# Spreading the value rows over the key partitions: by TensorE products into PSUM, or by transfers from DRAM into SBUF

**Profile.** How to read it: one execution, slowest core, us unless ns; L and a number is a source line. 1 busy time by engine, 2 the same in 40 slices (tenths; PEclk the granted TensorE clock), 3 DMA queues, 4 the chain that set the end, 5 groups by cost and what they waited for, 6 DMA issues and landing times.

```text
span 902.7 us, 17575 instructions
## 1 busy us (share of the span) xinstructions
PE 755.1 (84%) x4476; PEld 613.8 (68%) x4477; DVE 714.7 (79%) x1556; ACT 394.0 (44%) x871; POOL 538.0 (60%) x577
## 2 busy tenths in 40 slices
PE   4789995999999999999999877776788667766664
PEld 2568985999999999999999644443444434443332
DVE  7888993656566656655655699999999999999996
ACT  3444123445454545545454414344444444444422
POOL 2223984444444444344434288888877888878886
PEclk9675556999999999999999999999888998999997
DMA  6851001232333223223212200111111111111112
GB/s 174 243 170 43 1 0 58 58 68 73 55 90 69 65 58 90 84 46 92 59 47 83 57 26 21 47 47 48 47 38 35 38 46 46 46 44 44 46 44 61
DMA packets 72439, 56.63 MB, mean 63 GB/s; under 512 B 8208, under 2 KB 63648, under 8 KB 72416
## 3 DMA queue, kind: packets, MB, share of 16 engines
q1 hardware_dynamic: 63584, 38.27, 14.5%
q0 software_dynamic: 8832, 18.11, 8.7%
HBM read 36.68 MB, written 19.66 MB: 62 GB/s over the span
## 4 chain that ended last, share of the span: by engine, by line
PE 50%; DVE 33%; issue 10%; POOL 2%; DMA 2%; DVEq 1%; SPq 1%; ACT 1%; POOLq 0%; ACTq 0%
DVE state L1071 19%; PE psum L1281 14%; PE psum L1139 9%; PE psum L1140 9%; PE psum L1141 9%; DVE kv L1058 4%; PE psum L1241 3%; PE psum L1200 3%; DVE attn L1046 3%; PE psum L1261 2%; DVE bn_o L1033 1%; POOL y L594 1%; DVE q_state L1079 1%; DVE k_n L1025 1%; DMA x_rows<-in_x 1%
## 5 line engine op out<-in xcount | busy, mean ns | idle before, releaser
L1338 PE MATMUL psum<-q_state,collect 128*128 128x512 f32 x256 | 149.3, 668 | 92.6 <-DVE q_state L1079 88.1
L979 DVE SCALAR_TENSOR_TENSOR hidden<-psum,b_s,gated 128x256 f32<-128x256 f32 x288 | 137.5, 481 | 74.3 <-ACT gated L693 73.5
L566 POOL DMA_INDIRECT slot_rows<-xn_dram,tokens_now x148 | 146.1, 987 | 82.6 <-POOL tokens_now L562 58.2
L1071 DVE TENSOR_TENSOR_SCAN state<-decay,kv 128x512 f32<-128x512 f32 x128 | 194.0, 1516 | 0.0
L693 ACT ACTIVATE gated<-psum,b_s 128x256 f32<-128x256 f32 x288 | 136.7, 475 | 123.0 <-PE psum L1141 118.6
L594 POOL DMA_INDIRECT y<-y_dram,slots_now x128 | 160.5, 1254 | 29.4 <-issue 24.7
L1139 PE MATMUL psum<-xs_hi,w_hi 128*128 128x256 f32 x576 | 167.7, 291 | 4.5 <-issue 2.6
L1140 PE MATMUL psum<-xs_lo,w_hi 128*128 128x256 f32 x576 | 164.0, 285 | 0.0
L1141 PE MATMUL psum<-xs_hi,w_lo 128*128 128x256 f32 x576 | 164.0, 285 | 0.0
L1281 PE MATMUL psum<-w_s,hidden 128*128 128x128 f32 x1152 | 140.4, 275 | 0.0
L1281 PEld LDWEIGHTS psum<-w_s,hidden 128*128 128x128 f32 x1152 | 134.3, 192 | 0.0
(11 more groups left out here) (142 smaller groups left out, 1191.2 us busy)
## 6 DMA issues: line engine op xcount, KB each, us to landing
y_dram<-y_rows SPq DMA_DIRECT2D x72, 128.0 KB
w_raw<-in_w SPq DMA_DIRECT2D x20, 256.0 KB, 3.2
x_rows<-in_x SPq DMA_DIRECT2D x16, 256.0 KB, 3.0
xn_dram<-xn_rows SPq DMA_DIRECT2D x16, 256.0 KB, 2.4
x_res<-in_x SPq DMA_DIRECT2D x16, 256.0 KB, 3.6
out_rows<-attn SPq DMA_DIRECT2D x16, 256.0 KB, 2.4
slot_rows<-xn_dram,tokens_now POOLq DMA_INDIRECT x148, 2.6
w_s<-in_w SPq DMA_DIRECT2D x9, 256.0 KB, 2.7
```

The source lines that it names most:

```text
L566: pool.indirect_dma_start(slot_rows[:, h, s], None, xn_dram, bass.IndirectOffsetOnAxis(tokens_now[:, h, s:s + 1], 0)).then_inc(rows_in[h], 16)
L979: dve.scalar_tensor_tensor(out=hidden[:, h, c], in0=h_ps[c], scalar=b0_s[:, bass.ds(HC * e + c, 1)], in1=gated[:, c], op0=add, op1=mul).th ...
L1071: dve.tensor_tensor_scan(state[:, v % 4], decay[:, par], kv[:, v % 2], 0.0, mul, add).then_inc(state_ready, 1)
L1338: pe.matmul(o_ps[par], collect[:, v], q_state[:, v], start=(v == 0), stop=(v == HD - 1)).then_inc(collected, 1)
```

**Old kernel.**

| quantity | value |
|---|---|
| median time of 3 runs | 904.26 us |
| span of the profiled execution | 902.7 us |
| PE (TensorE matmul) busy | 755.1 us, 84% |
| DVE (VectorE) busy | 714.7 us, 79% |
| POOL (GpSimd) busy | 538.0 us, 60% |
| ACT (ScalarE) busy | 394.0 us, 44% |
| DMA over the span | mean 63 GB/s |

**Task.**

```python
q = _silu(x @ Wq.T).reshape(b, n, H, HD)
k = _silu(x @ Wk.T).reshape(b, n, H, HD)
v = _silu(x @ Wv.T).reshape(b, n, H, HD)
f = jax.nn.log_sigmoid(x @ Wf.T)
k = k / max(norm(k), EPS_NORM)
# for every token, per head a state of 8 keys x 8 values
S = exp(f) * S + k[..., :, None] * v[..., None, :]
o = einsum('bhk,bhkv->bhv', q, S)
o = o * sigmoid(x @ Wg1.T @ Wg2.T)
return layernorm(o) * ln_w @ Wo.T
```

**Modification.** The values of a unit are written to DRAM by a transfer that ScalarE starts (`v_dram`). SyncE then starts eight transfers per unit, one for each value column; each reads 16 rows of 2 KB eight times over and writes 128 partitions of `v_wide` (256 KB). The `kv` product takes its first operand from `v_wide` in SBUF in place of a PSUM bank. The spread products, the split of the values into `v_hi` (ScalarE) and `v_lo` (VectorE), the 0/1 matrices, their load and their eight casts on GpSimd are gone. `xy` now shares its buffer with `x_res`, so the load of `x_res` waits for the final sum of the unit before it in that buffer.

```diff
-POOL_CONSTS = 6 + HD
+POOL_CONSTS = 6
...
+    v_dram = nc.dram_tensor("v_dram", [UNITS, D, UNIT], F32, kind="Internal").ap()
...
-        spread = sb("spread", [P, HD, P], F32R)
...
+        v_wide = sb("v_wide", [P, HD, UNIT], to=late)
...
+        xy = x_res
...
             def load_res(u, par):
-                wait(sp, xy_ready, u - 1)
+                wait(sp, sum_ready, u - 1)
                 sp.dma_start(x_res[:, par], one(x_units, u)).then_inc(res_in[par], 16)
...
-            load_res(0, 0)
-            load_res(1, 1)
-            with sp.Fori(0, UNITS // 2 - 1) as i:
-                for par in range(2):
-                    store(2 * i + par, par)
-                    load_res(2 * i + par + 2, par)
+            def load_values(u, v):
+
+                wide = (v_dram[u] if isinstance(u, int) else v_dram[bass.ds(u, 1)].rearrange("u d t -> (u d) t"))
+                rows = wide.rearrange("(h v) t -> v h t", v=HD)[v]
+                wait(sp, kv_ready, HD * (u - 1) + v + 1)
+                sp.dma_start(v_wide[:, v], rows.unsqueeze(1).broadcast_to([H, HD, UNIT])).then_inc(v_in[v], 16)
+
+            def values_of(u):
+                sp.wait_ge(v_out, 16 * u + 16)
+                for v in range(HD):
+                    load_values(u, v)
+
+            def step(u, par, k, first, last):
+                if not last:
+                    values_of(u + 1)
+                if exists(u - 2):
+                    store(u - 2, par)
+                load_res(u, par)
+
+            values_of(0)
+            units_in_steps(sp, step)
...
-            for v in range(HD):
-                pool.tensor_copy(spread[:, v], spread_raw[:, v]).then_inc(pool_consts, 1)
...
+                wait(act, v_out, 16 * u)
...
-                act.activation(v_hi[:, par], v_s[:, par], ACT.Copy).then_inc(v_hi_ready, 1)
+                act.dma_start(one(v_dram, u), v_s[:, par]).then_inc(v_out, 16)
...
-            def low_v(u, par):
-
-                wait(dve, o_ready, u - 1)
-                dve.wait_ge(v_hi_ready, u + 1)
-                dve.tensor_tensor(v_lo[:, par], v_s[:, par], v_hi[:, par].bitcast(F32), sub).then_inc(v_lo_ready, 1)
...
-                dve.wait_ge(spread_done, at + 1)
+                dve.wait_ge(v_in[v], 16 * u + 16)
                 wait(dve, state_ready, at - 1)
-                dve.tensor_tensor(kv[:, v % 2], spread_ps[v], k_n[:, par], mul).then_inc(kv_ready, 1)
+                dve.tensor_tensor(kv[:, v % 2], v_wide[:, v], k_n[:, par], mul).then_inc(kv_ready, 1)
...
-                pe.matmul(spread_ps[v], spread[:, v], v_hi[:, par], start=True, stop=False)
-                pe.matmul(spread_ps[v], spread[:, v], v_lo[:, par], start=False, stop=True
-                          ).then_inc(spread_done, 1)
```

More of the change, by code:

```diff
@@ L63, in build @@
 def build(nc, x, w_proj, wg1, wg2t, wot, ln_w, gate_b, w0, w1, w2, b0, b1, b2,
-          ident_in, below_in, heads_in, spread_in, collect_in, center_in, iota_in, token_in, rank_in, out):
+          ident_in, below_in, heads_in, collect_in, center_in, iota_in, token_in, rank_in, out):
     xn_dram = nc.dram_tensor("xn_dram", [T, D], F32, kind="Internal").ap()
     y_dram = nc.dram_tensor("y_dram", [MAX_BLOCKS * BLOCK, D], F32, kind="Internal").ap()
+    v_dram = nc.dram_tensor("v_dram", [UNITS, D, UNIT], F32, kind="Internal").ap()
     x_units = x.rearrange("(u j p) d -> u p j d", p=P, j=UT)
@@ L86, in build @@
         proj_ps, turn_ps, wo_ps = bank[0], bank[5], bank[6]
-        spread_ps = [bank[1 + v % 3] for v in range(HD)]
         o_ps = [bank[4], bank[7]]
@@ L118, in build @@
         xn_rows = sb("xn_rows", [P, 4, UT, D], to=early)
-        spread_raw = sb("spread_raw", [P, HD, P], to=early)
+        pad_e = sb("pad_e", [P, HD, P], to=early)
         proj_raw = sb("proj_raw", [P, 5, D], to=early)
@@ L207, in build @@
         y2 = sb("y2", [P, 2, UT, D], to=late)
-        xy = sb("xy", [P, 2, UT, D], to=late)
         attn = sb("attn", [P, 2, UT, D], to=late)
@@ L211, in build @@
         v_s = sb("v_s", [P, 2, UNIT], to=late)
-        v_hi = sb("v_hi", [P, 2, UNIT], F32R, to=late)
-        v_lo = sb("v_lo", [P, 2, UNIT], F32R, to=late)
         decay_t = sb("decay_t", [P, UNIT], to=late)
@@ L293, in build @@
         proj_read = sem("proj_read")
-        v_hi_ready = sem("v_hi_ready")
-        v_lo_ready = sem("v_lo_ready")
+        v_out = sem("v_out")
+        v_in = [sem(f"v_in{v}") for v in range(HD)]
         decay_ready = sem("decay_ready")
@@ L300, in build @@
         kn_ready = sem("kn_ready")
-        spread_done = sem("spread_done")
         kv_ready = sem("kv_ready")
@@ L326, in build @@
                        (wot_s, wot), (lnw_s, ln_w), (center, center_in), (heads, heads_in),
-                       (spread_raw, spread_in), (collect, collect_in), (rank_c, rank_in),
+                       (collect, collect_in), (rank_c, rank_in),
                        (iota, iota_in), (token_c, token_in), (below_raw, below_in)]
@@ L1108, in step @@
                         sum_up(u - 2, par)
-                    if v == 3 and not last:
-                        low_v(u + 1, 1 - par)
                     if v == 4 and not first:
@@ L1118, in _ @@
             assert HD - 1 in DVE_V
-            low_v(0, 0)
             norm_keys(0, 0)
@@ L1358, in step @@
                 for v in range(HD):
[L1359 to L1362, removed]
                     if v > 0:
@@ L1382, in _ @@
             turn_norms(0, 0)
-            for v in range(3):
-                spread_v(0, 0, v)
             pe.wait_ge(experts_over, 1)
@@ L1410 @@
     row, col = np.arange(P)[:, None], np.arange(P)[None, :]
-    spread = np.stack([(row == (col // HD) * HD + v) for v in range(HD)], axis=1).astype(f32)
     collect = np.stack([(row // HD == col // HD) & (col % HD == v) for v in range(HD)], axis=1).astype(f32) * f32(0.5)
@@ L1430 @@
         heads_in=(row // HD == np.arange(H)[None, :]).astype(f32),
-        spread_in=spread,
         collect_in=collect,
```

**Outcome.** Run time went up by 2.6%.

The changed kernel takes 928.3 us (median of 4 runs, 925.28 to 929.28) against 905.0 us of the kernel before in the same comparison: 1.026 times as long, 95% interval 1.0242 to 1.0279, or 23.3 us more. The profiled executions span 927.4 and 902.7 us.

What follows compares the result with a forecast made beforehand. VectorE, busy 39.39 of 40 us, was taken to bound the kernel from 512 us; 2.4 less 0.7 is 1.7 us a unit, 27 over the stage, with 3 us lost and 3 regained: 930 us, 80% between 912 and 951.

Steps and rivals of the forecast that it cites:

- the main cause: In the attention stage, kv with both operands in SBUF waits for GpSimd's TENSOR_TENSOR to end, about 2.4 us a unit more.
- the two large terms: Per unit on VectorE: kv's waits behind GpSimd add about 2.4 us, the removed low part gives back 0.7 us.
- the two small ones: About 3 us of exposed transfer latency in the first unit, against about 3 us back from the early stage.
- TensorE's and ScalarE's savings: The spread products leaving TensorE and the cast on ScalarE are worth nothing by themselves.
- The size of the hold: kv's added waits behind GpSimd's instructions: about 0.65 + 0.65 + 0.65 + 0.4, or 2.4 us a unit.
- The four collisions: Four of GpSimd's six instructions a unit have kv under them: xy, and q_state of v 0, 2 and, partly, 4.
- The low part of the values: Leaves VectorE: 0.73 us a unit, 11.7 us over 16 units; if only this counts, about 895 us.
- The transfers: 2 MB a unit, over 8 us before first use: land in time, save about 3 us exposed in the first unit.
- The early stage: Gives about 3 us back with its casts and load.

**Why the prediction was right, and which of its terms were off.**

The measured time, 928.3 us, lies 1.7 us from the forecast of 930, and the main cause is the forecast one. That the two come so close is partly luck: the two large terms were both too large and opposite in sign, and the two small ones, 3 us each way, cancelled in the sum.

**The main cause: kv lost its PSUM operand and is now held by GpSimd.** The change moved kv's first operand from PSUM to SBUF, and with that kv no longer runs while GpSimd executes a TENSOR_TENSOR. The mean kv went from 0.68 to 1.08 us. Three runs isolate it. With the keys moved to PSUM, so that kv again had one operand there and everything else of the change stayed, the kernel took 901.8 us. With kv alone reading both operands from SBUF in the kernel before, without any transfer of values, it took 934.7 us against 904.3. With GpSimd's four query products of a unit cut to 16 columns, the changed kernel took 882.3 us, and the kv products and the final sum that had stood beside them fell from 1.75 to 0.70 us. The page SBUF — State Buffer of the Trainium skill states the rule in its section "SBUF: two separate sides": VectorE and GpSimd share one pair of ports, held exclusively for a whole instruction, and a VectorE instruction with two SBUF inputs needs it against a GpSimd instruction that reads SBUF. By that rule, the traces agree: kv begun at 741.12 ends at 742.87, 0.55 us after GpSimd's product ends at 742.32, while a kv with one operand in PSUM takes 0.65 to 0.69 us wherever it stands.

**VectorE bounds the stage, so TensorE's and ScalarE's savings are worth nothing.** Right: VectorE is busy 39.4 us of 40 after as before. Moving only kv's operand, with the spread products left on TensorE, gave the same kv and scan times as the full change.

**The size of the hold, predicted 2.4 us a unit: a little too large.** With only kv's operand moved, a unit took 25.91 us in the mean of eight against 23.93, so 1.98, and the kernel 30.4 us more, not 38. The four collisions were the ones named: kv beside the addition of the input's rows and beside the first three of GpSimd's query products. In the same eight units those kv products grew from about 0.68 to 1.51, 1.75, 1.77 and 0.95 us, and the scans behind them fell from 1.43, 1.69, 1.71 and 1.22 to 1.21. So the first three collisions add 0.6 us each, where 0.65 was forecast, and the fourth 0.27 in place of 0.4.

**The low part of the values, predicted to give back 0.7 us a unit, 11.7 in all: mis-sized, in proportion the larger error.** Taken out of the kernel before alone it gave 1.4 us (ratio 0.9988, 0.9976 to 1.0001), and a unit shrank by 0.11 us. In that kernel GpSimd's addition of the experts' rows and a query product behind it met the final sum, which took 3.34 us in place of 1.75, while the last scan fell from 2.60 to 1.21. The GpSimd instructions that start indirect transfers took 1.46 us in place of 1.23, and GpSimd's queue was nearly without idle time besides its issues (11 us of 335). So VectorE's holds moved rather than went. In the changed kernel GpSimd has room again (it idles 67 us of 335 for scans), and there the removal did count more: a unit is 25.50 us, where kv from SBUF with the low part kept gave 25.91, so 0.41 us, not 0.7. In the trace of the latter the low part starts 1.13 us after its scan and kv 0.58 us behind it; without it kv starts 1.32 us after the scan. So 0.39 us is what its place in the queue cost; the rest of its 0.66 us overlapped with time that kv waits anyway.

**The transfers, predicted to land in time save for the first unit at 3 us: right, but 1.1 us.** The first kv doesn't wait for its transfer; only the second does, 1.08 us. Later, median landings of 5.1 us, at 115 to 153 GB/s in stretches of 40 us, cost VectorE no idle time that the profile shows.

**The early stage, predicted to give 3 us back: not seen.** In the profiled executions of the three kernels with the eight casts and their load the stage's first keys are normalised at 511.63, 512.83 and 513.73 us, in the three without them at 510.09, 512.58 and 513.86. The means are 0.5 us apart, and the three of either kind differ among themselves by 2.1 and 3.8 us, so these executions don't show whether anything came back. The casts at least were not on the path: they were followed by a long wait in the kernel before, as its GpSimd timeline shows (in brackets the idle time before and its releaser):

```profile
53.17 1.95 POOL L531 CAST spread<-spread_raw 128x128 fp32r<-128x128 f32 x8
81.65 0.19 POOL L537 COPY row_now<-row_f 128x8 f32 x1 [26.52 <-DVEq L924]
```

GpSimd idled 26.5 us after them, waiting for VectorE. Whether the load of 512 KB cost anything isn't shown.

Together: 1.98 less 0.41 is 1.57 us a unit, 25.1 over 16 units; from the first kv to the end the stage grew by 24.9 us in the profiled executions. Predicted were 2.4 less 0.7, or 1.7. Both terms were too large, by about 0.4 and 0.3, so the difference came out much closer than its parts.

**What to carry to other kernels.**

Where VectorE bounds a stage and GpSimd runs elementwise instructions beside it, count which VectorE instructions read an operand from PSUM: here those ran through GpSimd's instructions at 0.67 us, and the same product with both operands in SBUF took 1.08 in the mean. Before moving an operand from PSUM to SBUF to spare TensorE, see whether the other operand can go to PSUM instead; that alone was worth 26.5 us here, though the result, 901.8 us, was only 0.3% under the kernel before. And take the saving of a removed instruction from what its successor waits for, not from its length: 0.73 us a unit of VectorE was worth 0.09 here.

**What the runs showed of the hardware beyond that.**

A hold can change its victim. With GpSimd's query products cut to 16 columns their own holds went, and the kernel was 46 us faster than the changed one; but the addition of the experts' rows, still of 512 columns, then held a kv product for 2.41 us where it had held a scan for 2.58.

The one recorded as first is not always the one that runs through. In the changed kernel the scan recorded from 730.38 took 2.58 us, although the GpSimd addition that it outlasts is recorded only from 730.59 to 731.86. Why isn't shown.

GpSimd waits as well. Of its 57 query products of 16 columns that begin from 545 to 880 us, 56 began while a VectorE product with both operands in SBUF still ran, took 0.43 to 0.58 us and ended 0.07 to 0.09 us after it (VectorE's until 702.13, GpSimd's from 701.70 to 702.20). The other one began beside a VectorE instruction that reads PSUM and took 0.23 us. A GpSimd TENSOR_TENSOR of 512 columns takes 1.26 us at its shortest in these traces.

In stretches of 40 us of the attention stage TensorE's granted clock was 0.89 to 1.00 of 2.4 GHz before and 0.73 to 0.84 after, that is, more of the time at 1.2 GHz, while the stage had lost its spread products and TensorE was busy for 22.5 to 28.9 us of 40 after against 26.9 to 30.7 before. The collect products went from 668 to 800 ns in the mean. The profile puts no idle time of VectorE down to them, so nothing shows that it cost anything here; it was not tried by itself.
